# Reordering the side stages of a batched attention and MLP kernel, with the values products two quads behind the scores

### What does this kernel compute?

```python
# x (16, 256, 128), ctx (16, 1601, 96)
def _L0_xattn_ref(x, y, wq, bq, wk, bk, wv, bv, wo, bo):
    q = (x @ wq + bq).reshape(B, Sq, H, D).transpose(0, 2, 1, 3)
    k = (y @ wk + bk).reshape(B, -1, H, D).transpose(0, 2, 1, 3)
    v = (y @ wv + bv).reshape(B, -1, H, D).transpose(0, 2, 1, 3)
    scores = jnp.einsum('bhqd,bhkd->bhqk', q, k) / jnp.sqrt(jnp.asarray(D, x.dtype))
    attn = jax.nn.softmax(scores, axis=-1)
    out = jnp.einsum('bhqk,bhkd->bhqd', attn, v)
    return out.transpose(0, 2, 1, 3).reshape(B, Sq, E) @ wo + bo

def _act_quant(x):
    scale = 127.0 / jnp.clip(jnp.max(jnp.abs(x), axis=-1, keepdims=True), 1e-05)
    return jnp.clip(jnp.round(x * scale), -128.0, 127.0) / scale   # forward value

def _L0_ffn_ref(x, w_gate, w_up, w_down):
    gate = jax.nn.silu(_bitlinear(x, w_gate))      # _bitlinear: act_quant(x) @ weight_quant(w).T
    up = _bitlinear(x, w_up)
    return _bitlinear(gate * up, w_down)

x = x + _L0_xattn_ref(_layernorm(x), ctx_768, ...)
x = x + _L0_ffn_ref(_layernorm(x), ...)
```

### Which lines change?

The side stages get new places: `k0` comes after unit 1, `x` and `q` come earlier, `k3` and `xq` later, `h0` comes right behind `flag` and in front of `v2`, `out0` and `gate1`, and every `up` follows its `gate` directly. VectorE's long functions `quantise_x` and `quantise_h` are cut in three pieces each, which stand between the takings of other stages; `x_normal` loses the addition of the bias, which is now `x_bias`. The values products run two quads behind the scores (`LAG = 2`), with 8 buffers of `probs` for 4. The wait of the scores on `exped` is made for every unit.

```diff
--- before.py
+++ after.py
@@ -32,14 +32,20 @@
 UNITS_GROUP = TILES * STRIPS // UNIT_PAIRS
 UNITS = GROUPS * UNITS_GROUP
 RING = 3
-PROBS = 4
+PROBS = 8
 
 
 
 QUADS = UNITS // 2
 CUT = 11
 SLOTS = [[(u + (2 if u < CUT else 0)) % RING for u in range(UNITS)], [(u + 1) % RING for u in range(UNITS)]]
-assert UNITS % RING == 1 and UNITS % PROBS == 0
+assert UNITS % RING == 1 and 2 * UNITS % PROBS == 0
+
+LAG = 2
+
+
+def probs_slot(par, u):
+    return (par * UNITS + u) % PROBS
 
 
 def reuse(par, u):
@@ -71,10 +77,10 @@
 
 
 
-STAGE_AT = {"k0": 3, "out1": 5, "k1": 7, "o": 9, "wo": 11, "k2": 13, "k3": 15, "x": 17, "xq": 19, "gate0": 21,
-            "q": 23, "up0": 25, "v0": 27, "v1": 29, "bound": 31, "flag": 33, "out0": 35, "gate1": 37, "h0": 39,
-            "up1": 41, "v2": 43, "v3": 47, "h1": 49, "down": 51}
-MAXIMUM_AT = STAGE_AT["out0"]
+STAGE_AT = {"k0": 1, "out1": 5, "k1": 7, "o": 9, "wo": 11, "x": 13, "k2": 15, "q": 17, "k3": 19, "v0": 21,
+            "xq": 23, "gate0": 25, "up0": 27, "v1": 29, "bound": 31, "flag": 33, "h0": 35, "v2": 37, "out0": 39,
+            "gate1": 41, "up1": 43, "v3": 45, "h1": 49, "down": 51}
+MAXIMUM_AT = STAGE_AT["h0"]
 STAGE_ORDER = sorted(STAGE_AT, key=STAGE_AT.get)
 
 MLP_ORDER = ["out1", "o", "wo", "xq", "down"]
@@ -485,7 +491,7 @@
                 n = KEYS[(u % UNITS_GROUP) // (STRIPS // UNIT_PAIRS)]
 
                 act.wait_ge(scored, b * UNITS + (u + 1))
-                act.activation(probs[0:n, u % PROBS, :], scores[0:n, SLOTS[par][u], :], ACT.Exp,
+                act.activation(probs[0:n, probs_slot(par, u), :], scores[0:n, SLOTS[par][u], :], ACT.Exp,
                                scale=SCORE_SCALE).then_inc(exped, 1)
 
             def tanh_gate(f, t, bank):
@@ -600,9 +606,8 @@
                     pe.wait_ge(shift_spread, SHIFTS * (b + 1))
 
 
-
                 back = reuse(par, u)
-                if (u % 2 == 1 or back < RING) and not (is_first(b) and u < RING):
+                if not (is_first(b) and u < RING):
                     pe.wait_ge(exped, b * UNITS + (u - back + 1))
                 for i in range(UNIT_PAIRS):
                     p = g * STRIPS + half * UNIT_PAIRS + i
@@ -623,7 +628,7 @@
                 pe.wait_ge(exped, b * UNITS + (2 * k + 2))
                 for c in range(STRIPS):
                     u, i = 2 * k + c // UNIT_PAIRS, c % UNIT_PAIRS
-                    pair = probs[0:n, u % PROBS, :].rearrange("k (a i q) -> k i a q", a=2, i=UNIT_PAIRS)[:, i]
+                    pair = probs[0:n, probs_slot(par, u), :].rearrange("k (a i q) -> k i a q", a=2, i=UNIT_PAIRS)[:, i]
                     last = pe.matmul(acc[32 * c:32 * c + VW, :], v_ones[0:n, par, t, g * STRIPS + c, :], pair,
                                      start=(t == 0), stop=(t == TILES - 1))
                 if t == TILES - 1:
@@ -722,7 +727,7 @@
                         if prep and u == STAGE_AT[f"k{i}"]:
                             make_k(n, i, stage_use(b, f"k{i}"))
                     if prep and u == MAXIMUM_AT:
-                        exact_maximum(n, 1 - par, stage_use(b, "out0"))
+                        exact_maximum(n, 1 - par, stage_use(b, "h0"))
                     for i in range(len(V_STEPS)):
                         if prep and u == STAGE_AT[f"v{i}"]:
                             make_v(n, i, stage_use(b, f"v{i}"))
@@ -759,7 +764,7 @@
                     if mlp and u == STAGE_AT["down"]:
                         make_down(f, stage_use(b, "down"))
                     if u % 2 == 1:
-                        k = u // 2 - 1
+                        k = u // 2 - LAG
                         if k >= 0:
                             values(b, par, k)
                         elif not is_first(b):
@@ -779,7 +784,8 @@
             pe.wait_ge(v_ready, len(V_STEPS))
 
             batches(pe, iteration)
-            values(B - 1, (B - 1) % 2, QUADS - 1)
+            for k in range(QUADS - LAG, QUADS):
+                values(B - 1, (B - 1) % 2, k)
             f = B - 1
             turn_out(f, 1, stage_use(B, "out1"))
             turn_o(f, stage_use(B, "o"))
@@ -871,11 +877,11 @@
                 dve.wait_ge(x_loaded, DMA * (n + 1))
                 moments_of(x_in, stats, moments, var_eps, var_ready)
 
-            def x_normal(n, par):
+            def x_bias(par):
+                dve.tensor_tensor(x_bo[:, par, :, :], x_in[:, :, :], bo_sb.unsqueeze(1).to_broadcast([P, TH, E]), ALU.add)
+
+            def x_normal(n):
                 dve.wait_ge(rstd_ready, n + 1)
-                if is_first(n):
-                    dve.wait_ge(consts_in, DMA)
-                dve.tensor_tensor(x_bo[:, par, :, :], x_in[:, :, :], bo_sb.unsqueeze(1).to_broadcast([P, TH, E]), ALU.add)
                 normalise(xn, x_in, moments, rstd).then_inc(xn_ready, 1)
 
             def take_x(n):
@@ -988,16 +994,19 @@
                 dve.reciprocal(scale[:, :], unit[:, :])
                 dve.drain()
 
-            def quantise_x(f):
-
+            def normalise_x(f):
                 dve.wait_ge(rstd2_ready, f + 1)
                 normalise(xn2, x2, moments2, rstd2)
+
+            def scale_x():
                 dve.drain()
                 dve.tensor_reduce(x_max[:, :], xn2[:, :, :], AX.X, ALU.max, apply_absolute_value=True)
                 dve.drain()
                 scale_of(x_max, x_unit, x_scale)
                 dve.tensor_scalar(x_scale[:, :], x_scale[:, :], QMAX, None, ALU.mult)
                 dve.tensor_scalar(x_unit[:, :], x_unit[:, :], 1.0 / QMAX, None, ALU.mult)
+
+            def round_x():
                 dve.drain()
                 dve.tensor_scalar(gate_half[:, :], x_unit[:, :], half_gate[:, 0:1], None, ALU.mult)
                 dve.tensor_scalar(up_unit[:, :], x_unit[:, :], w_mean[:, 1:2], None, ALU.mult)
@@ -1028,10 +1037,13 @@
                 if bank is stage:
                     taken.then_inc(stage_free, 1)
 
-            def quantise_h(f, *halves):
+            def largest_h(*halves):
                 cols = slice(halves[0], halves[-1] + 1)
                 dve.drain()
                 dve.tensor_reduce(h_max[:, cols], hid[:, cols, :], AX.X, ALU.max, apply_absolute_value=True)
+
+            def scale_h(*halves):
+                cols = slice(halves[0], halves[-1] + 1)
                 dve.drain()
                 dve.tensor_tensor(h_max[:, cols], h_max[:, cols], h_unit[:, cols], ALU.mult)
                 dve.drain()
@@ -1039,6 +1051,9 @@
                 dve.scalar_tensor_tensor(out=h_scale[:, cols], in0=h_scale[:, cols], scalar=QMAX, in1=h_unit[:, cols],
                                          op0=ALU.mult, op1=ALU.mult)
                 dve.tensor_scalar(out_unit[:, cols], out_unit[:, cols], down_unit[:, 0:1], None, ALU.mult)
+
+            def round_h(*halves):
+                cols = slice(halves[0], halves[-1] + 1)
                 dve.drain()
                 for t in halves:
                     dve.tensor_scalar(hid[:, t, :], hid[:, t, :], h_scale[:, t:t + 1], MAGIC, ALU.mult, ALU.add)
@@ -1070,7 +1085,9 @@
             def prepare(n, par):
                 x_moments(n)
                 split_k(0)
-                x_normal(n, par)
+                x_normal(n)
+                dve.wait_ge(consts_in, DMA)
+                x_bias(par)
                 split_k_again(0)
                 split_k(1)
                 dve.tensor_scalar(mask16[:, :], minus_mask, -1.0, None, ALU.mult)
@@ -1114,13 +1131,15 @@
 
             def iteration(b, par, mlp, prep):
                 n, f, other = b + 1, b - 1, 1 - par
+                if prep:
+                    take_k(n, 0)
+                    x_moments(n)
+                else:
+                    skip(1)
                 if mlp:
                     copy_acc(f, 1)
                 if prep:
-                    take_k(n, 0)
-                    x_moments(n)
-                else:
-                    skip(1)
+                    x_normal(n)
                 if mlp:
                     take_out(f, 1)
                 else:
@@ -1131,69 +1150,85 @@
                     skip(1)
                 if mlp:
                     take_o(f)
+                    take_wo(f, other)
+                else:
+                    skip(2)
+                if prep:
+                    take_x(n)
+                    x_bias(other)
+                    take_k(n, 2)
+                else:
+                    skip(2)
+                if mlp:
+                    normalise_x(f)
+                if prep:
+                    take_q(n)
+                    take_k(n, 3)
+                else:
+                    skip(2)
+                if mlp:
+                    scale_x()
+                if prep:
+                    take_v(n, other, 0)
                 else:
                     skip(1)
                 if mlp:
-                    take_wo(f, other)
+                    round_x()
+                    take_xq(f)
                 else:
                     skip(1)
                 if prep:
-                    x_normal(n, other)
```

(76 more changed lines are left out.)

### What does the profiler show before the change?

One profiled execution on the slowest core, in us unless ns is written; L12 is line 12 of the kernel. 1 busy time (PEld: TensorE's weight loads), 2 busy tenths in 40 slices (PEclk: granted clock), 3 DMA queues, 4 the chain that ended last, 5 costly groups with the idle time before them and its releaser, 6 DMA issues.

```text
span 1044.7 us, 20815 instructions
## 1 busy us (share of the span) xinstructions
PE 890.1 (85%) x7946; PEld 326.6 (31%) x7946; DVE 525.9 (50%) x1698; ACT 814.9 (78%) x884; POOL 185.9 (18%) x220
## 2 busy tenths in 40 slices
PE   6399889898888979888898988989888897988982
PEld 4133233333323333233333323323332332323321
DVE  6143554545555454555545455454545545455335
ACT  3289779787877979788787878978787787878990
POOL 0120303012030210303021030302203021130000
PEclk8599999999999999999999999999999999999995
DMA  5965634717455281634718263471734528263000
GB/s 110 196 104 95 108 60 81 119 37 123 73 86 86 60 126 52 108 63 88 110 50 127 59 105 64 90 110 37 129 70 81 88 61 122 55 112 55 7 1 10
DMA packets 83220, 86.72 MB, mean 83 GB/s; under 512 B 9267, under 2 KB 79508, under 8 KB 83092
## 3 DMA queue, kind: packets, MB, share of 16 engines
q1 hardware_dynamic: 81574, 84.73, 48.0%
q0 software_dynamic: 1536, 0.54, 0.3%
HBM read 60.04 MB, written 25.18 MB: 82 GB/s over the span
## 4 chain that ended last, share of the span: by engine, by line
PE 63%; DVE 14%; ACT 9%; issue 9%; DVEq 3%; DMA 2%; SPq 0%; POOL 0%; POOLq 0%
PE acc L627 30%; PE scores L611 15%; ACT probs L488 8%; PE stage L523 5%; PE stage L532 4%; DVE xn L866 2%; PE stage L640 2%; DVE gate_act L1019 2%; DVE x_scale L999 1%; ACT gate_tanh L493 1%; PE stage L548 1%; DVE v_ones L851 1%; DVE acc_sb L954 1%; PE stage L555 1%; PE stage L687 1%
## 5 line engine op out<-in xcount | busy, mean ns | idle before, releaser
L488 ACT ACTIVATE probs<-scores 128x1024 f32<-128x1024 f32 (+1 forms) x832 | 790.4, 1029 | 192.0 <-PE scores L611 191.8
L627 PE MATMUL acc<-probs,v_ones 128*18 128x512 f32 (+1 forms) x3328 | 453.4, 612 | 4.3 <-ACT probs L488 3.8
L611 PE MATMUL scores<-q_rows,k_rows 50*128 50x256 bf16 (+1 forms) x3328 | 261.7, 276 | 17.4 <-DMA q_rows<-s_scratch 15.6
L611 PEld LDWEIGHTS scores<-q_rows,k_rows 50*128 50x128 bf16 (+1 forms) x3328 | 131.8, 97 | 392.4 <-issue 371.2
L421 POOL TENSOR_TENSOR rstd<-var_eps,minus_half 128x2 f32<-128x2 f32 x32 | 24.0, 749 | 375.4 <-DVE var_eps L862 375.4
L627 PEld LDWEIGHTS acc<-probs,v_ones 128*18 128x18 f32 (+1 forms) x3328 | 59.0, 96 | 101.1 <-issue 41.1
L431 POOL DMA_DIRECT2D s_scratch<-shift_parts x16 | 8.9, 558 | 366.7 <-DVE shift_parts L948 366.7
L532 PE MATMUL stage<-kv_sb,y_t 97*128 97x128 f32 (+1 forms) x390 | 59.6, 292 | 14.0 <-DVE v_ones L851 14.0
L807 DVE TENSOR_SCALAR_CACHE_REDUCE k<-stage 128x512 f32<-128x512 f32 (+1 forms) x60 | 34.5, 576 | 69.6 <-PE stage L523 69.6
L954 DVE COPY acc_sb<-acc 114x512 f32<-114x512 f32 x32 | 22.1, 692 | 71.6 <-PE acc L627 71.6
L523 PE MATMUL stage<-y_t,kv_sb 97*128 97x512 f32 (+1 forms) x120 | 58.1, 567 | 0.0
(11 more groups left out here) (127 smaller groups left out, 638.7 us busy)
## 6 DMA issues: line engine op xcount, KB each, us to landing
k_rows<-k_scratch SPq DMA_DIRECT2D x192, 128.0 KB, 4.8
k_rows<-k_scratch SPq DMA_DIRECT2D x96, 144.2 KB, 5.6
k_scratch<-k_parts SPq DMA_DIRECT2D x32, 384.0 KB, 5.5
y_t<-ctx_t SPq DMA_DIRECT2D x15, 600.4 KB, 4.8
k_scratch<-k_parts SPq DMA_DIRECT2D x16, 432.8 KB, 6.9
q_rows<-q_scratch SPq DMA_DIRECT2D x96, 64.0 KB, 2.4
q_scratch<-q_parts SPq DMA_DIRECT2D x16, 192.0 KB, 6.7
x_in<-x SPq DMA_DIRECT2D x16, 128.0 KB, 4.7
```

Of the source, the lines that this page charges most:

```text
L488: act.activation(probs[0:n, u % PROBS, :], scores[0:n, SLOTS[par][u], :], ACT.Exp, scale=SCORE_SCALE).then_inc(exped, 1)
L611: last = pe.matmul(scores[0:KEYS[t], SLOTS[par][u], a * BANK + i * SQ:a * BANK + (i + 1) * SQ], k_rows[rows, par, p, t * P:t * P + KEYS[t] ...
L627: last = pe.matmul(acc[32 * c:32 * c + VW, :], v_ones[0:n, par, t, g * STRIPS + c, :], pair, start=(t == 0), stop=(t == TILES - 1))
```

### How long did it take before?

| | |
|---|---|
| time, median of 3 runs | 1047.61 us (1045.12 to 1051.56) |
| the profiled execution | 1046.77 us, span 1044.7 us |
| TensorE matmuls busy | 890.1 us, 85% |
| ScalarE busy | 814.9 us, 78% |
| VectorE busy | 525.9 us, 50% |
| GpSimd busy | 185.9 us, 18% |
| mean granted TensorE clock | 0.956 of full speed |

### Faster or slower?

The edit cost 1.1% of the run time.

The changed kernel takes 1056.64 us (median of 9 runs, 1053.64 to 1065.15) against 1046.13 us before (9 runs, 1043.86 to 1051.56). The ratio is 1.0113 with a 95% interval of 1.0084 to 1.0141, so the change made the kernel slower by about 1.1%. The profiled execution took 1053.64 us, with a span of 1051.6 us.

The account below looks back on a forecast made before the run. TensorE was taken to set the pace, busy 53.2 us of an entry's 61; waits falling from about 6.9 to 5.6 us save 1.3 us in each of 15 entries, 20 us, giving 1027 us, between 1006 and 1043.

Parts of the forecast that it names:

- The change removes no work from TensorE, so only these waits can shrink, and all they lose comes off the end.: Per entry, TensorE's waits of some 6.9 us were taken as all that could shrink, on the path of 15 entries.
- The saving at full clock: Over the whole kernel: 1.3 us less TensorE waiting in each of 15 entries, 20 us in all.
- The two sums behind the forecast: TensorE's waits per entry: old ones sum to about 6.9 us, new ones to 5.6 us.
- The wait before h0: TensorE waits about 2.6 us for flag read, branch, shift and rounding, branch's 0.7 included; values and scores cover only 1.5.
- up1: TensorE's wait before up1, directly behind its gate: 1.3 us for exponentials, tanh and VectorE's product.
- out1: TensorE's wait before out1: about 0.3 us, behind the later copy of the accumulator.
- The waits before v1, bound and q: TensorE's waits there go: 1.5 us saved before the second v stage and bound, and q's 1.1 in 9 entries.
- xq: TensorE's wait before xq falls from 2.7 to 0.7 us, as only the rounding stands behind v0; 2.0 saved.
- up0: TensorE's wait before up0, directly behind its gate: 0.7 us in the mean, as q had.
- The way to the other side that was named: h0 and gates wait a microsecond longer behind ScalarE's longer queue; 0.5 us more per entry, 1055 us; slower given 0.09.
- The lag: Longer lag of values behind scores costs no work; its 3.8 us of waits matter little, a deeper queue may absorb jitter.

### Why was the prediction wrong?

The prediction was 1027 us, between 1006 and 1043, faster by 20 us. Measured were 1056.64 us, slower by 10.5 us.

**The main cause.** The new order makes TensorE wait 2.3 to 2.7 us in front of h0, because that stage stands right behind the flag and needs VectorE's branch, shift and rounding in a row. In 10 of 13 full entries the granted clock falls there from the 2.4 GHz to the 1.2 GHz level. The stages behind it (values, scores, v2, out0) have no wait that could absorb the loss, and of the 11 drops at h0 in the trace five last about 10 us and six 3.4 us. With eight unread matmuls in that gap, and h0 still held until VectorE's rounding is done, the changed kernel took 1028.92 us in place of 1056.64: the clock cost 27.7 us. That is more than the 16.8 us by which the changed kernel, without this loss, is faster than the kernel before as it stood (1045.73 us beside that run). This timeline of TensorE in the changed kernel shows one drop (start, us, instruction, idle before):

```profile
573.11 0.61 PE L616 MATMUL scores<-q_rows,k_rows 50*128 50x256 bf16 x8
576.30 0.61 PE L692 MATMUL stage<-id,h_q 128*128 128x128 bf16 x4 [2.58 <-DVEq L1062]
576.84 1.91 PE L632 MATMUL acc<-probs,v_ones 128*18 128x512 f32 x8
578.68 1.04 PE L616 MATMUL scores<-q_rows,k_rows 50*128 50x256 bf16 x8
579.65 2.07 PE L538 MATMUL stage<-kv_sb,y_t 97*128 97x128 f32 x8
581.65 1.91 PE L632 MATMUL acc<-probs,v_ones 128*18 128x512 f32 x8
...
586.64 0.61 PE L616 MATMUL scores<-q_rows,k_rows 50*128 50x256 bf16 x8
587.19 0.39 PE L678 MATMUL stage<-w_tern,xq_t 128*128 128x512 bf16 x1
587.51 1.05 PE L632 MATMUL acc<-probs,v_ones 128*18 128x512 f32 x8
```

The scores of a pair take 0.61 us ahead of the gap and 1.04 behind it, a quad of values 1.91 us in place of 1.05. The Trainium skill tells, in "TensorE: Matmul & The Clock Gate", section "HAM oscillation — how this bites in real kernels", of a kernel that falls from 2.4 to 1.2 GHz at each wait for a DMA of some 3 to 5 us. This trace agrees in the two levels; its waits were shorter, 2.3 to 2.7 us, and the clock fell all the same. The filled gap shows that matmuls in the gap prevent the fall.

**"The change removes no work from TensorE, so only these waits can shrink, and all they lose comes off the end."** This is the step that failed. The same matmuls took 904.1 us and not 890.1. The number of instructions was fixed, but not their duration: that hangs on the clock, and the clock on where the waits lie. The profile of before already showed it, with a mean clock of 0.956 of which the first 122 and the last 114 us explain only a part: over the entries between them it was 0.98, and single entries were at 0.97.

**The saving at full clock: right in sign and about right in size, in part by luck.** Forecast were 1.3 us an entry, 20 us in all. Entries take 61.75 us in the mean in the kernel before with nine unread matmuls in the gap ahead of xq (13 entries, two of them with one slow stretch left), and 60.48 us in the changed kernel with the eight ahead of h0: 1.27 us. Over the whole kernel less came of it: the medians of these two filled kernels are 1041.3 and 1028.9 us, 12.4 us apart, and the profiled execution behind the 61.75 was the slowest of its ten. The two sums behind the forecast were both too low by nearly the same. The waits of an entry were put at 6.9 us before and 5.6 after; single entries at full clock had 7.8 (2.7 + 1.4 + 1.4 + 0.9 + 0.7 + 0.7) and 6.3 (2.5 + 2.3 + 1.2 + 0.3), or 6.5 with h0's mean.

**The single waits: nearly right.** The wait before h0 was forecast at 2.6 us and is 2.3 to 2.7. up1 was forecast at 1.3 and is 1.27; out1 at 0.3 and is 0.27. The waits before v1, bound and q went, as forecast. Too low were xq, at 0.7 for 1.24, and up0, at 0.7 for 1.26. For xq this timeline of VectorE in the changed kernel shows a part of it:

```profile
494.25 0.67 DVE L992 TENSOR_SCALAR x_unit<-x_max 128x2 f32<-128x2 f32 x1
495.00 0.17 DVE L994 RECIPROCAL x_scale<-x_unit 128x2 f32<-128x2 f32 x1
495.24 0.48 DVE L1006 TENSOR_SCALAR x_scale<-x_scale 128x2 f32<-128x2 f32 x1
...
496.64 0.52 DVE L1011 TENSOR_SCALAR gate_half<-x_unit,half_gate 128x2 f32<-128x2 f32 x1 [0.19 <-issue]
```

GpSimd in the same time:

```profile
493.70 1.21 POOL L451 TENSOR_TENSOR k_rest<-k,k_parts 128x577 f32<-128x577 f32 x1 [7.03 <-DVEq L817]
495.04 0.67 POOL L453 CAST k_parts<-k_rest 128x577 bf16<-128x577 f32 x1
495.85 1.29 POOL L455 TENSOR_TENSOR k_parts<-k_rest,k_parts 128x577 bf16<-128x577 f32 x1
```

Operations on two elements a partition take 0.67, 0.48 and 0.52 us, while others of that shape take 0.15 to 0.23. Each of the three ends within 0.02 us of the end of one of GpSimd's, which split the last 577 columns of k. The last of them, gate_half, took 0.23 us before the change and stands between v0 and xq, so it makes up 0.29 of the 0.54 us that the forecast lacked; the rest stays open. For up0 the forecast took over the mean of q's old wait (9.7 us in 15 entries). That mean was itself a product of the clock: before the change q waited 1.36 us in entries at full clock and 0 to 1.09 us where the clock had dropped at xq just ahead of it.

**Why the same kind of drop was nearly free before.** Before the change TensorE waited 2.65 us before xq, and the clock fell there too, in 9 of 14 entries, for some 3.4 us. But the drop lay over the stretch from gate0 to q, and there q waited in any case for tanh and VectorE's product, which do not run on TensorE's clock. A slower TensorE mostly arrived at q just in time. So the entries with that drop alone took 61.8 us in the median, and those at full clock 61.7. With nine unread matmuls in the xq gap the kernel before took 1041.3 us for 1045.7: filling bought 0.4% there, and 2.6% after the change. The wait before q grew by 9.3 us in sum, so most of what the clock gave back went there.

**The way to the other side that was named** (h0 and the gates waiting a microsecond longer, 1055 us) gave nearly the measured time for a reason that did not happen, so that its nearness is luck. h0 waited no longer than forecast, and the wait behind gate0, which contains ScalarE's exponentials and tanh, was 1.26 us and not longer than the 1.36 us behind it before the change.

**The lag.** That the longer lag costs nothing was not measured by itself, but nothing speaks against it: TensorE's waits for probs before the values went from 3.8 us in sum to 0.6, and with the new order and the longer lag the kernel with its h0 gap filled was below the kernel before. With the new order and a lag of one, which also needs the accumulator's copies moved, the kernel took 1093.6 us, with a new wait of 1.5 us before k1 in each entry. The wait on `exped` for every unit shows no cost: TensorE waits 0.8 us in sum for it before scores, as before the change.

**What the change could have been.** With h0 and v2 exchanged, so that the v matmuls run while VectorE branches, shifts and rounds, the kernel took 1001.48 us, 4.4% less than before the change. The wait before h0 went from 34.7 to 2.7 us (8.5 us of the branch now stand before v2), and the clock stayed at full speed in every one of the 13 entries.

What stays open: why the clock falls behind one wait and not behind another of the same length, why some drops last 3.4 us and others about 10 us although TensorE is busy throughout both, and how much the lag is worth by itself. The nine runs of the changed kernel spread from 1053.6 us, at a mean clock of 0.939, to 1065.2 us at 0.930, so how many entries drop, and for how long, differs from run to run.

### What carries over to other kernels?

When stages are reordered around a saturated TensorE, add up the longest single gap as well as the sum of the gaps: one of 2.6 us cost its length and 1.6 to 4.4 us more where the clock fell in it and busy matmuls followed, and almost only its length where a stage soon behind it waited anyway. Check the granted clock of single iterations first, and compare iterations with a drop and without one in the same trace; that difference is the price. A stage whose chain on another engine holds a branch should have a long matmul stage between the branch and itself.

### What did the runs show of the hardware that was not expected?

- A gap of 2.3 to 2.7 us on TensorE was followed by the 1.2 GHz level in most entries, but not in all: of the 13 full entries of the changed kernel three kept full clock over a gap of the same length. With h0 and v2 exchanged, waits of 1.24 to 1.6 us in each entry were never followed by it. But in the run with the new order and a lag of one the clock also fell at 263.2 us, with no wait longer than 1.33 and 1.26 us in the 20 us ahead of it, and in the run of the kernel before with its xq gap filled it fell at 135 us, behind waits of 1.36 and 0.93 us.
- Eight 128x512 bf16 matmuls whose result nobody reads, 120 in all, made the kernel 27.7 us faster.
- VectorE operations on two elements took 0.48 to 0.67 us beside GpSimd's work on k and 0.15 to 0.23 us otherwise; before the change one of them took 0.91 us in each entry. All 41 slow ones of the three lines x_unit, x_scale and gate_half in the changed kernel, and the 14 of x_scale before, began during a GpSimd instruction and ended within 0.05 us of its end. The Trainium skill, "SBUF — State Buffer", section "SBUF: two separate sides", tells of a port pair that GpSimd shares with some of VectorE's operations, and of which the one that starts first holds the other up for a whole instruction. These ends agree with that, but no run here moved GpSimd's work away to show it.
